# Semaphore increments moved from matmuls to drains of TensorE in the edge phase of a graph attention kernel

### What is the reference?

```python
Q = (jnp.einsum('nc,rch->rnh', x, Wq) + bq[:, None, :]).reshape(R, N, HEADS, OUT)   # K, V likewise
score = jnp.sum(Q[edge_type, dst] * K[edge_type, src], axis=-1) * OUT ** (-0.5)
seg = dst * R + edge_type
m = jax.ops.segment_max(score, seg, num_segments=N * R)
e = jnp.exp(score - m[seg])
alpha = e / jax.ops.segment_sum(e, seg, num_segments=N * R)[seg]
out = jax.ops.segment_sum(V[edge_type, src] * alpha[..., None], dst, num_segments=N)
y = _layernorm(x + out.reshape(N, HD) + bias, axis=-1)
```

### What was edited?

In the edge phase, four kinds of transposes and the aggregating matmuls lose their increments; a drain of TensorE behind them carries it. For the tiles, one drain after each pair adds 2 to `s_agg`, where each tile added 1. VectorE still waits for `s_agg` tile by tile.

```diff
 def turn_rows(c, m):
...
-                    done = nc.tensor.transpose(bank[7][0:1, u * P:(u + 1) * P], col, ident[:])
-                done.then_inc(s_rowT, 1)
+                    nc.tensor.transpose(bank[7][0:1, u * P:(u + 1) * P], col, ident[:])
+                pe.drain().then_inc(s_rowT, 1)
 def turn_carries(c, m):
...
-                nc.tensor.transpose(bank[7][:, 1:2], cbw[:, 1:P + 1], ident[0:1, 0:1]).then_inc(s_carT, 1)
+                nc.tensor.transpose(bank[7][:, 1:2], cbw[:, 1:P + 1], ident[0:1, 0:1])
+                pe.drain().then_inc(s_carT, 1)
 def weights_b(s):
...
-                    nc.tensor.transpose(bank[6][:, 0:P], sc[:, c % 2, :, :].rearrange("p h g -> p (h g)"), ident[:]
-                                        ).then_inc(s_ST, 1)
+                    nc.tensor.transpose(bank[6][:, 0:P], sc[:, c % 2, :, :].rearrange("p h g -> p (h g)"), ident[:])
+                    pe.drain().then_inc(s_ST, 1)
...
-                    nc.tensor.transpose(bank[6][:, P:2 * P], al[:], ident[:]).then_inc(s_aT, 1)
+                    nc.tensor.transpose(bank[6][:, P:2 * P], al[:], ident[:])
+                    pe.drain().then_inc(s_aT, 1)
 def aggregate(q, tiles):
...
-                        done = nc.tensor.matmul(bank[i][:, h * W:(h + 1) * W], ring[:, q % KS, i, h * P:(h + 1) * P],
-                                                oneh[:, q % 2, i, :], start=True, stop=True)
-                    done.then_inc(s_agg, 1)
+                        nc.tensor.matmul(bank[i][:, h * W:(h + 1) * W], ring[:, q % KS, i, h * P:(h + 1) * P],
+                                         oneh[:, q % 2, i, :], start=True, stop=True)
+                pe.drain().then_inc(s_agg, len(tiles))
```

### What does the profiler show before the change?

How to read it: one execution, slowest core, us unless ns; L and a number is a source line. 1 busy time by engine, 2 the same in 40 slices (tenths; PEclk the granted TensorE clock), 3 DMA queues, 4 the chain that set the end, 5 groups by cost and what they waited for, 6 DMA issues and landing times.

```text
span 2681.9 us, 25796 instructions
## 1 busy us (share of the span) xinstructions
PE 1699.1 (63%) x6003; PEld 1153.8 (43%) x6003; DVE 1676.5 (63%) x3077; ACT 989.5 (37%) x3902; POOL 1753.1 (65%) x1794
## 2 busy tenths in 40 slices
PE   7999999999940544444445554444444455544589
PEld 3444444444410444444444444444444444444555
DVE  8888244444426666666666666666666666666566
ACT  2233400000000554555455554445554444444511
POOL 1000457777767777777777777777777777777155
PEclk9999999999975665656565666566565655665655
DMA  5333679999988666666666666666666666666123
GB/s 183 112 124 123 241 260 366 364 364 362 362 298 288 195 191 189 191 191 190 188 192 190 189 191 188 191 189 190 191 193 193 188 191 192 192 193 190 51 77 100
DMA packets 285618, 553.26 MB, mean 206 GB/s; under 512 B 43605, under 2 KB 167719, under 8 KB 285466
## 3 DMA queue, kind: packets, MB, share of 16 engines
q0 software_dynamic: 106496, 327.26, 41.0%
q1 hardware_dynamic: 142836, 156.41, 17.6%
q10 hardware_dynamic: 36134, 67.94, 7.2%
HBM read 397.78 MB, written 153.65 MB: 206 GB/s over the span
## 4 chain that ended last, share of the span: by engine, by line
POOL 40%; PE 28%; issue 21%; DVE 5%; DMA 3%; ACT 2%; SPq 0%; DVEq 0%; POOLq 0%; ACTq 0%
POOL region L386 29%; PE sums L557 21%; POOL region L391 11%; DVE region L839 3%; PE sums L661 2%; PE sums L659 2%; DMA region<-q_tab,qidx 2%; ACT region L776 2%; PE sums L618 1%; PE sums L554 1%; DVE region L971 1%; DVE region L973 0%; PE bank L508 0%; DMA q_pre<-region 0%; DMA region<-in_dst 0%
## 5 line engine op out<-in xcount | busy, mean ns | idle before, releaser
L618 PE MATMUL sums<-region 128*128 128x130 f32 x3328 | 776.9, 417 | 760.3 <-DVE region L1037 620.6
L618 PEld LDWEIGHTS sums<-region 128*128 128x128 f32 x3328 | 713.6, 320 | 816.2 <-issue 550.4
L386 POOL DMA_INDIRECT region<-kv_tab,kvidx x832 | 858.1, 1031 | 259.3 <-issue 250.0
L776 ACT ACTIVATE region<-region 128x64 f32<-128x64 f32 x3328 | 811.6, 333 | 1.0
L557 PE MATMUL sums<-region,acc 128*128 128x512 f32 (+2 forms) x1568 | 674.4, 578 | 0.8 <-DVE region L950 0.8
L369 POOL DMA_INDIRECT region<-q_tab,qidx x391 | 372.0, 951 | 413.8 <-DVE qidx L875 252.6
L391 POOL DMA_INDIRECT region<-q_tab,qidx x441 | 442.5, 1003 | 134.5 <-issue 134.5
L971 DVE TENSOR_TENSOR region<-region 128x1024 f32<-128x1024 f32 x208 | 254.4, 1223 | 396.5 <-DMA region<-q_tab,qidx 380.2
L1033 DVE TENSOR_TENSOR acc<-acc,sums 128x256 f32 x832 | 348.2, 418 | 145.8 <-DVE acc L1033 124.5
L557 PEld LDWEIGHTS sums<-region,acc 128*128 128x128 f32 (+1 forms) x1568 | 286.1, 190 | 314.7 <-issue 303.5
L756 ACT COPY region<-bank 128x128 f32<-128x128 f32 x26 | 6.9, 265 | 1120.4 <-PE bank L598 1120.4
(11 more groups left out here) (175 smaller groups left out, 916.4 us busy)
## 6 DMA issues: line engine op xcount, KB each, us to landing
kv_tab<-region ACTq DMA_DIRECT2D x48, 1280.0 KB, 7.7
q_pre<-region SPq DMA_DIRECT2D x391, 128.0 KB, 5.2
region<-q_pre SPq DMA_DIRECT2D x391, 128.0 KB
q_tab<-region SPq DMA_DIRECT2D x48, 640.0 KB, 3.2
region<-q_tab,qidx POOLq DMA_INDIRECT x832, 3.8
region<-kv_tab,kvidx POOLq DMA_INDIRECT x832, 3.6
region<-in_x SPq DMA_DIRECT2D x96, 128.0 KB, 3.2
out<-region SPq DMA_DIRECT2D x48, 128.0 KB, 1.7
```

What stands on the lines that cost most here:

```text
L386: pool.indirect_dma_start(ring[:, s % KS, i, :], None, kv_tab, bass.IndirectOffsetOnAxis(ap=kvidx[:, t:t + 1], axis=0)).then_inc(s_got[s % ...
L618: done = nc.tensor.matmul(bank[i][:, h * W:(h + 1) * W], ring[:, q % KS, i, h * P:(h + 1) * P], oneh[:, q % 2, i, :], start=True, stop=True)
L776: done = nc.scalar.activation(ring[:, q % KS, i, h * D:(h + 1) * D], ring[:, q % KS, i, C + h * D:C + (h + 1) * D], ACT.Copy, scale=alT[:, ...
```

### How fast was the old version?

| what | value |
|---|---|
| measured, median of 3 | 2685.64 us |
| profiled execution, its own time | 2683.68 us |
| span in its profile | 2681.9 us |
| GpSimd busy in the span | 1753.1 us (65%) |
| VectorE busy | 1676.5 us (63%) |
| TensorE matmuls busy | 1699.1 us (63%) |
| ScalarE busy | 989.5 us (37%) |
| 1600 to 1800 us, busy: GpSimd, VectorE, ScalarE, TensorE | 154.47, 134.73, 99.06, 96.68 us |
| 2500 to 2560 us, busy: GpSimd, VectorE, ScalarE, TensorE | 1.47, 36.75, 44.55, 36.99 us |
| granted clock of TensorE, mean of the span | 0.707 |

### Faster or slower?

Change in run time: +0.38%.

The changed kernel takes 2696.82 us (median of 8; 2691.46 to 2700.22), beside 2685.62 us before (8; 2683.38 to 2688.38). The ratio is 1.0038 with a 95% interval of 1.0027 to 1.0049, so 10.2 us slower, 7.3 to 13.2 us.

The account below looks back on a forecast made before the run. The prediction took GpSimd's gathers to bound the edge phase. It added 2 to 5 us for the tight step and 4 to 6 us for the last steps, together about 8 us: 2693 us, range 2682 to 2708 us.

Parts of the forecast that it names:

- The bound: Edge phase, some 1,600 us: GpSimd, issuing gathers back to back, is the limit; VectorE usually doesn't see a later increment.
- The term for the tight step: Where a chunk's scores are transposed: two drains of 0.1 to 0.2 us delay a gather, 2 to 5 us in all.
- The term for the last steps: After the gathers: VectorE starts a tile later, 0.62 us plus 0.15 us of drain in eight steps; 4 to 6 us.
- The strongest way to the other side: Edge phase: drains nearly free, VectorE's shifted work collides less with gathers, 2679 us; faster by over 0.2% given 0.08.

### Why was the prediction right in its sum and wrong in its parts?

**The main cause.** The 10.2 us come from the last steps, after the gathers, where TensorE's sums and VectorE's additions follow each other without slack. With drains behind the pairs in the last 14 passes alone the kernel before became 7.5 us slower (ratio 1.0028, 1.0016 to 1.0040); with the increments put back on the matmuls in those passes alone, and every other drain left in, the loss was gone (ratio 0.9999, 0.9988 to 1.0010). What remains between 7.5 and 10.2 us lies within the intervals; drains behind the chain's transposes alone measured 1.0008 (0.9998 to 1.0018), so up to some 5 us, or nothing, may be theirs.

**How it works.** VectorE adds four tiles in a step, and TensorE may not overwrite them until VectorE has ended. With one increment for two tiles VectorE starts a tile later, 1.29 us after the first matmul instead of 0.82 us, and it ends later too and lets TensorE begin again later. At the high clock a step grows from 3.36 to 3.82 us, at the low clock from 4.62 to 5.73 us. ScalarE, which feeds these steps, needs 3.83 us a step. Before, TensorE fell behind by 0.8 us in each step at the low clock and won back almost 0.5 us in each at the high one. Now it falls behind by 1.9 us and wins back nothing. So the loss depends on how many of the last steps run at the low clock: an execution in which the clock rose in the first of eight such steps lost 2.9 us between the last scores and the next phase (61.27 against 58.35 us); in two others, with three low steps, the next phase began 9.57 and 9.49 us after ScalarE's end, against 4.11 us in an execution with three low steps but without drains in them. Without drains one to three of these steps were at the low clock too, so the runs don't show that the drains delay its rise.

All eight traces fit this. From the last scores to the next phase it is 57.61 to 58.80 us in the four kernels that keep an increment for each tile in the last steps, 60.32 us with the common increment alone (one low step), 61.27 us with drains and one low step, and 65.10 and 65.95 us with drains and three. Between 0.8 and 2.4 us of the last three differences lie before the eight steps, where the last chain of the softmax weights still runs. The largest difference in a trace is 8.3 us (65.95 against 57.61 us, both with VectorE's product of queries and keys replaced by a reduction); why the timed difference has its middle at 10.2 us stays open. The other executions were timed without a profile; how many low steps each had is not known.

A rival is the mean granted clock of TensorE, which drains behind all pairs do lower: 0.684 to 0.695 in the executions of the changed kernel, 0.698 to 0.712 in those of the kernel before that ran beside the experiments. It is not the cause. With the increments put back in the last passes alone the clock stayed low (0.688 to 0.700) and the loss was gone; with drains in the last passes alone it was that of the kernel before (0.699 to 0.713) and the loss was there.

**The bound was right.** The prediction said that GpSimd's gathers set the pace of the edge phase and that a later increment would mostly go unseen there. So it is: GpSimd waited as long with the drains as without, 0.3 us between gathers. The gathers' phase was 3.2 us longer in the profiled execution of the changed kernel (1689.5 against 1686.3 us from first to last gather of keys), but 1690.4 us in the kernel with drains in the last passes alone, whose gathers meet no drains until their end. So the runs don't show that difference to come from the drains.

**The term for the tight step fell.** It said that the drains would delay a gather by 2 to 5 us in all, in the step of each chunk in which the scores are transposed, because the sums end at 1640.40 us and a gather starts at 1640.55 us. That step was read from who released last. But the idle time in front of that gather was 0.30 us, the same as between gathers that wait for nothing, so the row shows no delay and the room behind it can't be read from it. In the changed kernel the longest wait for TensorE is still 0.3 us, and with the drains kept everywhere but in the last passes the time was that of the kernel before (ratio 0.9999, 0.9988 to 1.0010), so that at most 2.7 us are left for this term.

**The term for the last steps was right in mechanism and too small.** It took 0.62 us for the later increment and 0.15 us for the drain, reckoned them as 0.7 us (they make 0.77) for each of eight steps, 5.6 us, and then 4 to 6 us, because part would hide behind ScalarE and part return at the high clock. Measured, the drains behind the pairs there cost 7.5 us. Two sizes were off. A low step grew by 1.11 us, not 0.7 (a high one by 0.46 us): the later increment made 0.66 us, near the 0.62 us foreseen, but the drain made 0.45 us, three times the 0.15 us assumed; the weight loads of the next tiles stop for 0.38 us behind it. And nothing returns at the high clock, since a step of 3.82 us is ScalarE's own pace (3.83 us). The two errors, a term that fell and one too small, offset each other: 8 us foreseen, 10.2 us measured. That the sum came so near is in part luck.

**The strongest way to the other side did not come.** It said that shifted work of VectorE would meet the gathers less often. Meetings do cost time: with VectorE's product of queries and keys replaced by a reduction of the same length, which does not hold the gathers, the kernel took 2603.55 us, 3% less. But in that form the drains still cost 10.2 us (2613.73 us), so meetings with this product have no visible part in the change's time.

The Trainium skill, page "TensorE: Matmul & The Clock Gate", section "The cost: per-tile semaphore tail", says that the increments follow one another when the matmul of every tile carries one, and that a single one on the last matmul is safe and shortens the tail by some 26 ns for each one saved. Taken alone that would speak for fewer increments. Here half of the tiles' increments were taken away from the kernel before without any drain, and it became 3.5 us slower (ratio 1.0013, 1.0003 to 1.0022): the reader started a tile later, and that outweighs what the tail may have saved, which no run here shows apart.

### What carries over to other kernels?

A semaphore increment for each tile lets the reader overlap with the next tile; merging increments, or putting them on a drain, cost nothing that could be measured here while another engine set the pace, but it cost a part of a tile's time in each step where writer and reader follow each other in a loop. So cost it in the stretch where the engine that set the pace has run out of work: compare the loop's step with the pace of the engine that feeds it, at each level of the clock, because a loop that is just as fast as its feeder never makes up what it once lost. A releaser named in the trace with no more idle time than its neighbours shows no wait.

### What did the runs show of the hardware that was not expected?

A gather's issue on GpSimd is held while VectorE multiplies two operands from SBUF. This is the kernel before, first the gathers and then VectorE in the same stretch:

```profile
1616.50 0.94 POOL L386 DMA_INDIRECT region<-kv_tab,kvidx  x1 [0.30 <-issue]
1617.75 1.47 POOL L391 DMA_INDIRECT region<-q_tab,qidx  x1 [0.30 <-issue]
...
1617.18 1.23 DVE L971 TENSOR_TENSOR region<-region 128x1024 f32<-128x1024 f32 x1 [2.64 <-DMA region<-q_tab,qidx]
1618.44 1.22 DVE L973 TENSOR_REDUCE region<-region 128x16 f32<-128x1024 f32 x1
```

The gather that starts during the product lasts 1.47 us instead of 0.94 us and ends 0.81 us after the product; the reduction behind it, with one operand, holds nothing. With a reduction of the same length in the product's place, a gather that starts within such a reduction takes 0.95 us (start 1504.00 us, reduction from 1503.26 to 1504.48 us), and all gathers of the edge phase took 1222.0 us instead of 1300.6 us, and the kernel 3% less. The Trainium skill, page "SBUF — State Buffer", section "SBUF: two separate sides", says that VectorE and GpSimd share a pair of ports under an exclusive lock, which an instruction of VectorE with two inputs from SBUF takes too, against GpSimd instructions that read SBUF. The trace agrees as far as it goes: the product with two inputs holds the gather, the reduction with one doesn't. It does not show the lock itself.

A drain of TensorE between two pairs of tiles stopped the weight loads for 0.38 us at the low clock and for 0.27 us at the high one in the last steps; without drains the 16 loads of a step are one stretch. Drains behind all pairs also go with a lower mean granted clock, 0.684 to 0.695 against 0.698 to 0.712 without them; no run shows why.
